# First layer of a graph kernel: slots of one tile instead of two, and block ends without conditions

**Trace summary.** The page is one execution under the profiler, slowest core; times in us unless marked ns, Lnnn a source line. Parts: engine busy times, 40 slices in busy tenths (PEclk is TensorE's granted clock), DMA queues, the critical chain, the costliest instruction groups (busy, mean ns, idle before and its releaser), DMA issues.

```text
span 3521.4 us, 71586 instructions
## 1 busy us (share of the span) xinstructions
PE 2740.9 (78%) x10748; PEld 1348.3 (38%) x10749; DVE 2452.4 (70%) x4801; ACT 1855.0 (53%) x7107; POOL 2225.3 (63%) x2799
## 2 busy tenths in 40 slices
PE   5857778777878778788888888888888888888780
PEld 3634444444444444333333333333333333333230
DVE  5664545454545454488888888888888888888876
ACT  2601212121212111388888888888888888888430
POOL 0147777777777676377777777777777777777300
PEclk9978898888888988999999999999999999999995
DMA  4413433333333333587888887888887888888638
GB/s 123 137 42 116 122 107 117 108 115 114 118 106 116 112 104 120 164 267 270 268 273 271 271 270 267 271 274 275 270 274 265 281 274 269 275 275 274 227 106 243
DMA packets 268010, 699.99 MB, mean 199 GB/s; under 512 B 41820, under 2 KB 88492, under 8 KB 267776
## 3 DMA queue, kind: packets, MB, share of 16 engines
q0 software_dynamic: 163328, 547.48, 47.5%
q1 hardware_dynamic: 104448, 150.45, 13.9%
HBM read 617.52 MB, written 80.24 MB: 198 GB/s over the span
## 4 chain that ended last, share of the span: by engine, by line
PE 29%; issue 26%; POOL 18%; DVE 10%; DMA 10%; DVEq 4%; POOLq 1%; SPq 1%; ACT 0%; ACTq 0%
PE bank L1376 16%; POOL arena L745 11%; DMA arena<-kv_rows,gather_rows 7%; POOL arena L770 6%; PE bank L1388 5%; PE bank L1456 2%; DVE arena L1163 2%; PE bank L1422 2%; DVE arena L1216 1%; POOL arena L758 1%; DVEq L536 1%; DVE arena L1156 1%; PE bank L1395 1%; DVEq L1163 1%; DVE arena L1203 1%
## 5 line engine op out<-in xcount | busy, mean ns | idle before, releaser
L876 ACT ACTIVATE arena<-arena 128x64 f32<-128x64 f32 x5104 | 1269.1, 334 | 15.1
L745 POOL DMA_INDIRECT arena<-kv_rows,gather_rows x928 | 905.0, 975 | 500.6 <-issue 440.9
L733 POOL DMA_INDIRECT arena<-xg_rows,gather_rows x928 | 889.0, 958 | 522.9 <-issue 237.0
L1422 PE MATMUL bank<-arena 128*128 x1856 | 932.4, 625 | 315.6 <-DVE arena L1203 219.0
L1203 DVE TENSOR_TENSOR arena<-arena,bank 128x1024 f32<-128x1024 f32 x464 | 565.8, 1219 | 286.3 <-PE bank L1422 159.4
L1422 PEld LDWEIGHTS bank<-arena 128*128 128x128 f32 x1856 | 318.0, 191 | 751.6 <-issue 751.5
L1376 PE MATMUL bank<-arena 128*128 128x512 f32 x1176 | 549.9, 626 | 23.0 <-DVE arena L1149 16.4
L1216 DVE TENSOR_REDUCE arena<-arena 128x16 f32<-128x1024 f32 x464 | 561.3, 1210 | 0.0
L1441 PE MATMUL bank<-arena 128*64 128x260 f32 x3712 | 519.2, 398 | 12.0 <-DVE att L1194 10.8
L1156 DVE SCALAR_TENSOR_TENSOR arena<-arena,att,bank 128x128 f32<-128x128 f32 x464 | 159.5, 344 | 525.6 <-PE bank L1388 399.0
L1388 PE MATMUL bank<-arena 128*128 128x128 f32 x1856 | 346.3, 330 | 202.1 <-DVE arena L1156 145.3
(11 more groups left out here) (160 smaller groups left out, 1728.7 us busy)
## 6 DMA issues: line engine op xcount, KB each, us to landing
kv_rows<-arena SPq DMA_DIRECT2D x49, 512.0 KB
arena<-in_x_dram SPq DMA_DIRECT2D x96, 256.0 KB, 2.7
arena<-xg_rows,gather_rows POOLq DMA_INDIRECT x928, 2.7
arena<-kv_rows,gather_rows POOLq DMA_INDIRECT x928
x_rows<-arena SPq DMA_DIRECT2D x98, 128.0 KB
h_rows<-arena SPq DMA_DIRECT2D x98, 128.0 KB
q_rows<-arena SPq DMA_DIRECT2D x49, 256.0 KB
arena<-q_rows SPq DMA_DIRECT2D x98, 128.0 KB, 4.7
```

The source lines that it names most:

```text
L733: pool.indirect_dma_start(out=xg_in[:, 2 * it.r + t, :], out_offset=None, in_=xg_dram, in_offset=bass.IndirectOffsetOnAxis(ap=gather_rows[ ...
L745: pool.indirect_dma_start(out=kv_in[:, it.r % RING, t, :], out_offset=None, in_=kv_dram, in_offset=bass.IndirectOffsetOnAxis(ap=gather_row ...
L876: last = nc.scalar.activation(message[:, it.r % RING, t, h, 0:DH], kv_in[:, it.r % RING, t, D + h * DH:D + (h + 1) * DH], ACT.Copy, scale= ...
L1422: last = nc.tensor.matmul(bank[:, 2 * (it.r % 2) + t, :], onehotT[:, it.r % 2, t, :], q_ring[:, bass.ds(windows[t] % QR * D, D)], start=Tr ...
```

**Starting point.**

| | before |
|---|---|
| median of three runs | 3514.66 us |
| profiled execution | 3523.31 us |
| its span in the trace | 3521.4 us |
| busy over the span: TensorE, VectorE, GpSimd, ScalarE | 78%, 70%, 63%, 53% |
| gathers of the first layer | 928, from 161.5 to 1417.4 us |
| stretch 400 to 1400 us: GpSimd's gathers | 753, busy 719.3 us |

**Task.**

```python
h = relu(layernorm(x))                                   # 6250 x 512
x = x + (segment_sum((h @ W_gcn)[src] * edge_weight[:, None], dst) + b_gcn) @ W_fc.T + b_fc
h = relu(layernorm(x))
q, k, v = h @ Wq, h @ Wk, h @ Wv                         # 8 heads of 64
s = exp(clip((k[src] * q[dst]).sum_per_head / 8, -5, 5))
a = segment_sum(v[src] * s, dst) / (segment_sum(s, dst) + 1e-6)
x = x + batchnorm(h + a) * gamma + beta
```

**Patch.** A chunk becomes one tile. There are now 831 + 48 = 879 slots, rounded up to 880, and they are handled in 440 pairs: a pair is two gathers, two one-hots, two products (each to its own columns of PSUM, no longer summed there) and two dependent adds on VectorE. The ring still holds 24 tiles. A group is still four slots, which are now four tiles, so its numbers are loaded after every second pair. The conditions inside the block end go: the block before the first and the one before that are worked too, on buffers of zeros, and all counts shift by one or two. The tables are built for 880 columns in two halves. Core of the diff:

```diff
-CHUNK = 2 * P
+CHUNK = P
-LONG = 12
+LONG = 24
     NS = NC + NB - 1
+    NS += NS % 2
+    FP = NS // 2
+    LP = LONG // 2
...
-            if not it.exists or not (it.r % GROUP == GROUP - 1 or (it.fixed and it.n == NS - 1)):
+            if not group_ended(it):          # it.exists and it.r % (GROUP // 2) == GROUP // 2 - 1
                 return
...
@@ GpSimd
-                it = Item(turn, place, 0, NS, LONG)
+                it = Item(turn, place, 0, FP, LP)
                 it.wait(pool, index_ready)
-                it.wait(pool, summed, back=LONG)
+                it.wait(pool, summed, back=LP)
...
@@ ScalarE
-                    with act.If(blocks > 2):
-                        attention_rows(before_last(blocks, 2))
-                    with act.If(blocks > 1):
-                        turned_rows(before_last(blocks))
+                    attention_rows(blocks)
+                    turned_rows(blocks)
...
@@ VectorE
+            nc.vector.memset(h1T, 0.0)
+            nc.vector.memset(h1, 0.0).then_inc(h1_ready, 1)
...
-                with dve.If(blocks > 1):
-                    dve.wait_ge(rows_stored, before_last(blocks) * 64)
-                    dve.sem_inc(go, 1)
+                dve.wait_ge(rows_stored, blocks * 64)
+                dve.sem_inc(go, 1)
...
                     it.wait(dve, summed)
-                    it.wait(dve, added, back=1)
-                    nc.vector.scalar_tensor_tensor(block_sum[:, it.r % GROUP, :], block_sum[:, (it.r - 1) % GROUP, :],
-                                                   slot_scalar(same_block, it),
-                                                   bank[:, it.r % 2, 0:P], ALU.mult, ALU.add).then_inc(added, 1)
-                it = Item(turn, place, 3, NS, LONG)
+                    for t in range(2):
+                        at = (2 * it.r + t) % GROUP
+                        wait_tile(dve, added, it, (t + 1) % 2, back=1 - t)
+                        nc.vector.scalar_tensor_tensor(block_sum[:, at, :], block_sum[:, (at - 1) % GROUP, :],
+                                                       pair_scalar(same_block, it, t),
+                                                       bank[:, it.r % 2, t * P:(t + 1) * P], ALU.mult,
+                                                       ALU.add).then_inc(added, 1)
+                it = Item(turn, place, 2, FP, LP)
...
-                    with dve.If(blocks > 2):
-                        values_out(before_last(blocks, 2))
+                    values_out(blocks)
                     first_residual(blocks)
...
@@ TensorE
-                    it.wait(pe, added, back=2)
+                    it.wait(pe, added, back=2, per=2)
                     for t in range(2):
-                        last = nc.tensor.matmul(bank[:, it.r % 2, 0:P], xg_in[:, 2 * it.r + t, :], onehot_w[:, 2 * it.r + t, :],
-                                                start=(t == 0), stop=(t == 1))
+                        last = nc.tensor.matmul(bank[:, it.r % 2, t * P:(t + 1) * P], xg_in[:, 2 * it.r + t, :],
+                                                onehot_w[:, 2 * it.r + t, :], start=True, stop=True)
                     last.then_inc(summed, 1)
                 def block_end(blocks):
-                    with pe.If(blocks > 1):
-                        turn_h1(before_last(blocks))
+                    turn_h1(blocks)
                     pe.wait_ge(hidden_ready, blocks)
                     nc.tensor.matmul(bank[:, 2, :], hidden, w_fcT, start=True, stop=True).then_inc(fc_done, 1)
-                    with pe.If(blocks > 1):
-                        with pe.If(blocks > 2):
-                            banks_free(before_last(blocks, 2))
-                        project(before_last(blocks))
+                    banks_free(blocks)
+                    project(blocks)
```

More of the change, by code:

```diff
@@ L95, in build_program @@
     assert COUNTS > GROUP
-    assert MODULUS ** GROUP <= 1 << 24 and LONG % GROUP == 0
+    assert MODULUS ** GROUP <= 1 << 24 and LONG % GROUP == 0 and NS % GROUP == 0
     AW = D + HEADS
@@ L105, in build_program @@
     assert (NONE + 1) * CHUNK < 1 << 24 and NG * P * CHUNK < 1 << 24
-    assert HID == P and D == 512 and NS <= 512 and NW == -(-N // WINDOW)
+    assert HID == P and D == 512 and NW == -(-N // WINDOW)
     ctx = ExitStack()
@@ L157, in take @@
                 return v
[L160 to L163, removed]
+        c = TableCarver(NW * HALF - 6 * NS)
+        first_rows = c.take(NS, dt=i32)
+        dst_in_block = c.take(NS)
+        weight_of = c.take(NS)
         same_block = c.take(NS)
@@ L215, in build_program @@
         c = Carver(shared_at)
-        xg_in = c.take(2 * LONG, HID)
-        onehot_w = c.take(2 * LONG, P)
+        xg_in = c.take(LONG, HID)
+        onehot_w = c.take(LONG, P)
         block_sum = c.take(GROUP, P)
@@ L251, in halves @@
             for low, high in ((0, half), (half, count)):
-                reach = range(max(0, low - blocks + 1) // CHUNK, min(NG - 1, (high - 1) // CHUNK) + 1)
-                assert high - low <= 512 and (reach[0] * CHUNK - 1 + blocks - 1 < low or reach[0] == 0)
+                reach = range(max(0, low - blocks + 1) // P, min(NG - 1, (high - 1) // P) + 1)
+                assert high - low <= 512 and (reach[0] * P - 1 + blocks - 1 < low or reach[0] == 0)
                 found.append((low, high, reach))
             return found
+        first_halves = halves(NS, NB)
         window_halves = halves(TS, NW)
-        widest = max(high - low for low, high, reach in window_halves)
-        groups = max(len(reach) for low, high, reach in window_halves)
+        widest = max(high - low for low, high, reach in first_halves + window_halves)
+        groups = max(len(reach) for low, high, reach in first_halves + window_halves)
         c = TableCarver()
@@ L271, in build_program @@
         chunk_no = c.take(NG)
-        tile_no = c.take(2 * NG)
-        chunk_end = c.take(2 * NG)
+        chunk_end = c.take(NG)
         window_start = c.take(NW - 1)
         window_no = c.take(NW)
-        passed = c.take(2 * NG, NW - 1)
-        blocks_passed = c.take(2 * NG)
+        passed = c.take(NG, NW - 1)
+        blocks_passed = c.take(NG)
         partition_no = c.take(1)
@@ L281, in build_program @@
         at = c.at
[L282 to L288, removed]
+        later = [c.take(groups, widest) for _ in range(2)]
+        selects = [c.take(groups, widest) for _ in range(2)]
+        assert c.at <= NW * HALF - 6 * NS
+        end_rows = TableCarver(at).take(4, NS)
+        assert 4 * NS <= 2 * groups * widest
         c = TableCarver(at)
@@ L386, in build_program @@
         index_ready = sem("index_ready")
-        xg_gathered = [sem(f"xg_gathered{r}") for r in range(LONG)]
+        xg_gathered = [sem(f"xg_gathered{r}") for r in range(LP)]
         onehot_w_ready = sem("onehot_w_ready")
@@ L495, in slot_finish, with group_ended @@
         def slot_finish(engine, it):
-            at = finished[0:1, it.n:it.n + 1] if it.fixed else finished[0:1, bass.ds(it.n, 1)]
+            at = it.n * 2 + 1
+            at = finished[0:1, at:at + 1] if it.fixed else finished[0:1, bass.ds(at, 1)]
             return engine.value_load(at, min_val=0, max_val=MODULUS ** GROUP - 1)
+        def group_ended(it):
+            return it.exists and it.r % (GROUP // 2) == GROUP // 2 - 1
         def each_finished(engine, it, block_end):
-            if not it.exists or not (it.r % GROUP == GROUP - 1 or (it.fixed and it.n == NS - 1)):
+            if not group_ended(it):
                 return
@@ L505, in each_finished @@
             with engine.If(digits > 0):
-                for i in range(it.r % GROUP + 1):
+                for i in range(GROUP):
                     blocks = engine.snap(digits // MODULUS ** i % MODULUS)
@@ L511, in each_counted @@
         def each_counted(engine, it, block_end):
-            if not it.exists or not (it.r % GROUP == GROUP - 1 or (it.fixed and it.n == NS - 1)):
+            if not group_ended(it):
                 return
-            at = group_ends[0:1, it.n:it.n + 1] if it.fixed else group_ends[0:1, bass.ds(it.n, 1)]
+            at = it.n * 2 + 1
+            at = group_ends[0:1, at:at + 1] if it.fixed else group_ends[0:1, bass.ds(at, 1)]
             ends = engine.value_load(at, min_val=0, max_val=COUNTS * (NB + 1) - 1)
             def rest(k):
-                if k <= it.r % GROUP:
+                if k < GROUP:
                     with engine.If(ends % COUNTS > k):
@@ L576, in step1 @@
                     sp.sem_inc(go, 1)
-                    it.wait(sp, h1_ready)
+                    it.wait(sp, h1_ready, back=-1)
                     sp.sem_inc(go, 1)
@@ L585, in step1 @@
                 if it.exists:
-                    it.wait(sp, rows_stored, back=1, per=64)
+                    it.wait(sp, rows_stored, per=64)
                     sp.sem_inc(go, 1)
@@ L589, in step1 @@
                 it = Item(turn, place, -1, NB)
-                if it.exists:
```

(93 more changed lines are left out.)

113 lines of the change are left out of this document (37 added, 76 removed).

**Forecast.** It took the first layer's TensorE and VectorE loop, about 25.2 us a block, as the bound. Savings of 26 and 25 us against costs of 75 to 95, 45 and 12 us gave 80 us more: 3595 us, range 3470 to 3680.

**Outcome.** Change in run time: +9.8%.

The changed kernel takes 3862.31 us (median of four runs, 3858.87 to 3868.96) against 3515.36 us for the kernel before (3508.02 to 3522.43): a ratio of 1.0979, with a 95% interval from 1.0953 to 1.1005. It is 347 us slower. The span of the profiled execution went from 3521.4 to 3857.2 us, 335.8 us more.

A forecast was written before the change was run, and what follows sets the result against it.

The forecast's parts named there:

- The loop of TensorE and VectorE bounds the layer, the saved gathers are mostly off the path.: First layer's edge loop: TensorE and VectorE set about 25.2 us a block; 48 saved gathers, 60 us of GpSimd, mostly off-path.
- 24 slots fewer give 26 us.: First layer's edge loop: removing 24 of 464 slots at about 1.1 us each takes 26 us off.
- The second add costs 150 to 190 us of VectorE time, of which half is on the path, 75 to 95 us.: VectorE's tile work: 440 further dependent adds, cycle from 0.77 to about 1.2 us; half counted, 75 to 95 us more.
- The checks cost 90 us, half on the path, 45 us.: Group checks: 220 instead of 116, each idling VectorE about 0.86 us; 90 us, half on the path, 45 us more.
- The conditions give 25 us.: Block ends: dropped conditions save perhaps 0.5 us at each of 49 block ends, 25 us less.
- The empty block costs about 12 us once.: Block ends without conditions: the empty block's products add about 12 us once.

**Why the prediction was wrong.**

The direction was right and the size was not: 3595 us were forecast with 3470 to 3680 us as the range, and the kernel takes 3862 us.

**The main cause of the measured outcome.** VectorE now adds every tile, with a second add that must wait for the first, and block ends are checked after every four tiles instead of every eight. Put into the kernel before, these two alone give 6.5%, 227 us (3760.31 against 3532.86 us), of the changed kernel's 9.8%, 347 us. The unconditional block ends work against them: alone they make the kernel 1.7% faster, beside the adds and checks 1.1%, which leaves 1.053 of before. The other 4.4% come with two things that overlap. One is the loop's code on TensorE and VectorE, which holds 24 copies of the block end instead of 12: put into the kernel that has the adds, checks and block ends on slots of two tiles, it takes all 4.4%. The other is the form of the changed loop, with one-tile chunks in pairs: with the code cut short, to 6 copies, the changed kernel still takes 1.085, so that this form accounts for 3.1% and the longer code there for 1.3%.

Step by step:

- "The loop of TensorE and VectorE bounds the layer, the saved gathers are mostly off the path." Right. GpSimd's wait for TensorE grew from 83.3 to 326.2 us in 1000 us, and a kernel with all the parts but the smaller chunk, so with 48 gathers more, was as slow (1.0972 against 1.0979).
- "24 slots fewer give 26 us." Not found in that comparison, which leaves nothing for them, and with short code on both sides the kernel with one-tile pairs is even 3.1% slower than the one with two-tile slots (1.0849 against 1.0535). Two differences stand in the rows: the changed kernel builds its one-hots two pairs ahead instead of three slots, and its second add starts 0.49 us after the first, where in the kernel before with the second add put in it was 0.38 us (a constant as its factor instead of a table's column). 0.11 us in 440 pairs would be 48 us, an estimate, of the 110 us. That is argued from rows; no run separates the two.
- "The second add costs 150 to 190 us of VectorE time, of which half is on the path, 75 to 95 us." This is the step that failed first. The cycle was nearly right: 1.36 us for a pair without a check, where 1.2 us was forecast. (The count of 440 further adds was not: 880 less 464 is 416.) But none of it was hidden: with the second add alone put into the kernel before, it cost 163 us for 464 slots. VectorE's 331 us of waiting for TensorE (from 400 to 1400 us), which were taken as room, lie mostly at block ends: 39 of the 78 waits, one for nearly each of the 40 blocks, last over 4 us and make 290 of the 331 us. Here is one, with what TensorE does meanwhile, the 24 products that make q, k and v (kernel before; start us, us, engine, line, operation, idle before):

```profile
810.69 13.43 PE L1376 MATMUL bank<-arena 128*128 128x512 f32 x24 [1.31 <-DVE arena L1149]
824.71 0.35 DVE L1156 SCALAR_TENSOR_TENSOR arena<-arena,att,bank 128x128 f32<-128x128 f32 x1 [9.35 <-PE bank L1388]
```

The tile work stands between these waits, and there TensorE waits for VectorE. An idle share averaged over both phases is no room in the one that matters.
- "The checks cost 90 us, half on the path, 45 us." Failed in the same way: twice as many checks alone cost 134 us, 1.16 us each, with no further tile work on any engine. The 0.86 us of idling for one check, read from a single row, was somewhat low; the halving was the larger miss. Together with the add they gave 227 us and not 297 us.
- "The conditions give 25 us." Right in direction, too small: 60 us alone. In the kernel with nothing but unconditional block ends, instruction packets stopped almost entirely (51 in all, 234 before), and with them VectorE's stops of over 2 us for issue, 32 in 1000 us before. The forecast did not think of that. With the adds and checks beside them the packets came back (232 in all), and the same block ends were worth some 40 us.
- "The empty block costs about 12 us once." It is two sets of q, k, v products more, not one: 1224 records instead of 1176, at 24 a set. At about 11 us a set that is 22 us; no run prices it alone, and it is inside the 60 us gained.
- Missing altogether: the length of the code, and the clock. Of the four copies of the block end behind each check, three never run with these inputs, yet twelve more such copies on TensorE and on VectorE cost 72 us in the kernel before and about 150 us in the one nearest to the changed kernel; cutting them from 24 to 6 in the changed kernel gave 1.3% (46 us). And TensorE, kept waiting, is granted the lower clock for more of the time: 0.73 on the mean instead of 0.88, with two products at 1.22 us where the granted clock is 0.50 and at 0.71 us where it is 1.00. Each of the two main parts alone brought the clock to 0.76, which fits their overlap; how much of the 227 us is the clock and how much the wait was not separated.

The Trainium skill ("Runtime: NRT & Kernel Launch", Instruction fetch mechanics) says that an engine's instructions are fetched ahead in order, in blocks of 16 KiB, that TensorE's store is larger than the others', and that a taken branch whose target isn't there has to wait for a fetch. The 16,384-byte packets that rose from 18 to 332 agree with that, and so do TensorE's stops: in each of the 24 stops of over 2 us for issue from 400 to 1400 us in the changed kernel (81.5 us in all) such a packet moved. The packets of the other instruction queue differ from the page: they are of 8,192 bytes, and the measurement decides. One of them starts about 2.1 us before the end of every long stop of VectorE, in the kernel before (32 stops of 2.5 to 3.3 us) as with the never-run copies (48 stops).

So the traces show where the longer code costs: by 64 us more of VectorE's stops in 1000 us where it cost 72 us, and by 103 us of TensorE's stops in 1000 us where it cost about 150 us. Why taking TensorE's stops out of the changed kernel gave back only 46 us stays open; TensorE's wait for VectorE's adds grew there from 200.9 to 239.9 us.

**What to carry to other kernels.**

An engine's idle time is room for added work only in the phase in which it is idle. Where two engines hand a small tile back and forth, as here, an instruction or a check added on the one that sets the pace can count in full (163 us for 464 adds of 0.29 us here), and TensorE's granted clock may sink besides. Keep sums in PSUM where that saves another engine an instruction, and check rarely. In a loop with branches, count the code that never runs as well: shorten it, and look in the profile at the instruction queues and at waits of over 2 us for issue to see whether the loop stays loaded.

**What the runs showed of the hardware.**

- Code that never runs costs time: with twelve more unreached bodies in the loop on TensorE and on VectorE, the same 71586 instructions took 72 us longer (1.0209 [1.0170, 1.0248]).
- Waits for code look like this: VectorE stands 2.5 to 3.7 us for issue, and an 8,192-byte instruction packet starts about 2.1 us before it goes on (32 of 32 such stops in the kernel before, 48 of 48 with the unreached bodies). TensorE stands 2.1 to 4.3 us, with 16,384-byte packets (24 of 24 in the changed kernel).
- Dropping the conditions inside the block ends took the small instruction packets from 216 to 33 and the time down by 60 us; with the adds and checks in the kernel, it left the packets where they were (217 and 214) and took some 40 us off. On ScalarE twelve more bodies cost nothing (1.0528 against 1.0535).
- With one 0.29 us add more per slot, TensorE's granted clock over 1000 us fell from 0.88 to 0.76. TensorE was busy for as long (797.1 against 794.4 us) with fewer instructions (2367 against 2687).
